# Four-layer Fourier network with attention and experts: the inverse stage's pointwise product on four 64x64 tiles, with a layer-alternating layout of the stored pixels

**Trace summary.** One profiled execution on the slowest core, in us unless ns is written; L12 is line 12 of the kernel. 1 busy time (PEld: TensorE's weight loads), 2 busy tenths in 40 slices (PEclk: granted clock), 3 DMA queues, 4 the chain that ended last, 5 costly groups with the idle time before them and its releaser, 6 DMA issues. The chain is left out here.

```text
span 3080.4 us, 65084 instructions
## 1 busy us (share of the span) xinstructions
PE 2629.7 (85%) x27131; PEld 1694.6 (55%) x27131; DVE 1577.3 (51%) x2552; ACT 1567.5 (51%) x2659; POOL 191.7 (6%) x237
## 2 busy tenths in 40 slices
PE   7559998978899899669998977899799577882999
PEld 4556665648566566566665657566422156642444
DVE  3136666752466677326666752466500376746443
ACT  1213336742456677225566753355499567851333
POOL 0000000000000000000000000000000222220443
PEclk9779999988899999889999998899899888995999
DMA  7845448966899799669988967799665200001432
GB/s 241 246 127 172 168 164 311 322 192 172 252 294 291 273 328 308 140 187 288 295 283 299 322 203 179 233 291 296 221 225 178 51 1 1 1 1 40 94 88 63
DMA packets 243649, 603.67 MB, mean 196 GB/s; under 512 B 28415, under 2 KB 108991, under 8 KB 241087
## 3 DMA queue, kind: packets, MB, share of 16 engines
q1 hardware_dynamic: 243359, 599.51, 62.7%
HBM read 396.12 MB, written 203.93 MB: 195 GB/s over the span
## 5 line engine op out<-in xcount | busy, mean ns | idle before, releaser
L604 ACT ACTIVATE work<-P,small 128x512 f32<-128x512 f32 x512 | 323.8, 683 | 536.0 <-PE P L477 499.3
L371 PE MATMUL P<-cst,work 128*128 128x128 f32 (+1 forms) x3760 | 547.3, 285 | 48.9 <-ACT work L626 13.7
L371 PEld LDWEIGHTS P<-cst,work 128*128 128x128 f32 (+1 forms) x3760 | 410.4, 143 | 206.6 <-issue 157.6
L426 PE MATMUL P<-W,work 128*64 128x64 f32 x4096 | 283.6, 307 | 129.9 <-ACT work L575 129.5
L472 PE MATMUL P<-work,wbd 128*128 128x512 f32 x768 | 371.5, 606 | 0.0
L477 PEld LDWEIGHTS P<-cst,ATs 64*128 64x128 f32 x4096 | 248.4, 187 | 194.1 <-issue 194.1
L426 PEld LDWEIGHTS P<-W,work 128*64 128x64 f32 x4096 | 282.0, 239 | 132.4 <-issue 98.7
L738 DVE COPY ATs<-P 128x512 f32<-128x512 f32 x256 | 177.0, 692 | 327.5 <-PE P L371 327.5
L750 DVE BATCH_NORM_STATS2 W<-work 128x6 f32<-128x512 f32 x512 | 327.1, 680 | 19.8 <-ACT work L604 19.2
L477 PE MATMUL P<-cst,ATs 64*128 64x128 f32 x4096 | 297.5, 285 | 0.0
L780 DVE COPY work<-P 128x512 f32<-128x512 f32 x384 | 247.1, 684 | 73.0 <-PE P L371 72.9
(11 more groups left out here) (166 smaller groups left out, 3031.2 us busy)
## 6 DMA issues: line engine op xcount, KB each, us to landing
work<-z_d SPq DMA_DIRECT2D x384, 512.0 KB, 6.0
z_d<-work SPq DMA_DIRECT2D x256, 512.0 KB, 4.0
W<-in_wmix SPq DMA_DIRECT2D x96, 512.0 KB, 6.8
X_d<-work SPq DMA_DIRECT2D x128, 256.0 KB, 5.0
work<-X_d SPq DMA_DIRECT2D x32, 1024.0 KB, 12.4
G_d<-work SPq DMA_DIRECT2D x128, 256.0 KB, 3.3
work<-G_d SPq DMA_DIRECT2D x256, 128.0 KB, 5.4
hz<-z_d SPq DMA_DIRECT2D x64, 512.0 KB, 4.6
```

The costliest lines, as they stand in the source:

```text
L371: return nc.tensor.matmul(out, in_, ident[0:n, 0:n], start=True, stop=True, is_transpose=True)
L426: last = nc.tensor.matmul(P[n % 8][f * 64:f * 64 + 64, i * 64:i * 64 + 64], xm[:, :, x * 4 + y], W[:, 4 * (c + f) + y, x * 64:x * 64 + 64] ...
L604: nc.scalar.activation(y[:, h], P[4 + 2 * (a.q % 2) + h][:, :].rearrange("p (j n) -> p j n", n=128), ACT.Identity, bias=bias0 if first els ...
```

**Old kernel.**

| what | value |
|---|---|
| time, three runs | 3084.08, 3089.99, 3083.77 us (median 3084.08) |
| profiled execution: its own time, its span | 3082.53 us, 3080.4 us |
| mean granted TensorE clock | 0.926 |
| busy, share of the span | PE 85%, PEld 55%, DVE 51%, ACT 51%, POOL 6% |
| 300 to 400 us, inverse stage of layer 0 | PE 100.00 us, DVE 63.16, ACT 31.94, DMA share 0.50, 170 GB/s |
| 900 to 1000 us, inverse stage of layer 1 | PE 100.00 us, DVE 63.18, ACT 58.85, DMA share 0.94, 293 GB/s |
| 1700 to 1800 us, forward stage of layer 3 | PE 100.00 us, DVE 75.38, ACT 74.21, DMA share 0.96, 324 GB/s |

**Task.**

```python
def _spectral_conv(h, w1, w2):
    xf = jnp.fft.rfft2(h)
    top = jnp.einsum('bixy,ioxy->boxy', xf[:, :, :M1, :M2], w1)
    bot = jnp.einsum('bixy,ioxy->boxy', xf[:, :, -M1:, :M2], w2)
    of = jnp.zeros(xf.shape, dtype=xf.dtype)
    of = of.at[:, :, :M1, :M2].set(top)
    of = of.at[:, :, -M1:, :M2].set(bot)
    return jnp.fft.irfft2(of, s=(h.shape[-2], h.shape[-1]))
...
h = jnp.einsum('bhwi,ic->bhwc', x, fc0_w) + fc0_b
h = h.transpose(0, 3, 1, 2)
for l in range(LAYERS):
    sc = _spectral_conv(h, w1r[l] + 1j * w1i[l], w2r[l] + 1j * w2i[l])
    pw = jnp.einsum('bihw,oi->bohw', h, pw_w[l]) + pw_b[l][None, :, None, None]
    y = sc + pw
    mean = y.mean(axis=(0, 2, 3), keepdims=True)
    var = y.var(axis=(0, 2, 3), keepdims=True)
    y = (y - mean) * jax.lax.rsqrt(var + EPS)
    y = y * gamma[l][None, :, None, None] + beta[l][None, :, None, None]
    h = jax.nn.gelu(y, approximate=False)
```

**Modification.** The pointwise product of a step becomes four matmuls of 64x64 tiles with 512 columns, one for each half of the rows and of the columns of the array. A stored pixel array holds an image on each half of the partitions in one layer and half of the rows of both images in the next: a layer reads one form and writes the other. The first inverse transform therefore takes all 16 columns of half the rows (or of one image) per group, as 32 matmuls of 64 columns in place of 16 of 128, and its constants and the copy out of PSUM are ordered accordingly. In layer 0 the three input channels lie on partitions 0 to 2 and 64 to 66. Outputs are collected in two buffers of 2048 columns instead of two of 1024, and stored as two transfers after every second step. The mixed spectra are asked for four steps earlier. The forward stage reads the two forms with other access patterns.

```diff
-    i1 = np.kron(np.eye(2), np.block([[c.T, s.T], [-s.T, c.T]]))
+
+    i1 = np.block([[c.T, s.T], [-s.T, c.T]]).reshape(2 * KY, 2, 2, SIDE // 2).transpose(0, 2, 1, 3).reshape(2 * KY, 128)
+    i1 = np.kron(np.eye(2), i1)
...
-        wc6 = sb("wc6", [96, 128])
+        wc6 = sb("wc6", [128, 128])
+        fcp = sb("fcp", [128, 128])
...
-        ybuf = [part(16384, 1024), part(17408, 1024)]
+        ybuf = [part(12288, 2048), part(16384, 2048)]
...
+        z_y = z_d.rearrange("(t u) p (x k n) -> t u x k p n", u=2, x=2, k=2)
...
+        def image_half(l, x, w):
+
+            return (x, w) if l % 2 == 0 else (w, x)
+        QCOL = (0, 2, 1, 3)
...
+        def ychunk(a, h):
+
+            o = h * 1024 + a.q % 2 * 512
+            return ybuf[a.q // 2][:, o:o + 512]
...
+                def load_mixed(n):
+                    for v in range(2):
+                        for h in range(2):
+                            sp.dma_start(Gt[n.par][v * 64:v * 64 + 64, h * 512:h * 512 + 512], G_s[h, n.t, n.par, v]).then_inc(gl[n.par], 16)
+                load_mixed(At(0, 0, 0, 0))
...
-                    if q == 0 and a.ok:
-                        wait(sp, "pI1", l * 32 + a.pair * 2 - 2)
-                        for v in range(2):
-                            for h in range(2):
-                                sp.dma_start(Gt[u][v * 64:v * 64 + 64, h * 512:h * 512 + 512], G_s[h, a.t, u, v]).then_inc(gl[u], 16)
+                    n = At(t, u, q, -4)
+                    if q == 0 and n.ok:
+                        wait(sp, "pI1", l * 32 + n.pair * 2 - 2)
+                        load_mixed(n)
...
-                    if b.ok:
+                    if b.ok and b.q % 2 == 1:
 
                         sp.wait_ge(S["eY"], l * 128 + b.s * 2 + 2)
-                        sp.dma_start(z_q[b.t, b.par, :, b.q], ybuf[b.q % 2]).then_inc(yst[b.q % 2], 16)
+                        for x in range(2):
+                            sp.dma_start(z_y[b.t, b.par, x, b.q // 2], ybuf[b.q // 2][:, x * 1024:x * 1024 + 1024]).then_inc(yst[b.q // 2], 16)
                     if not a.ok:
                         return
-                    wait(sp, "pY", l * 128 + a.s * 2 - 14)
-                    o = slice(q * 1024, q * 1024 + 1024)
+                    if a.pair >= 2:
+                        sp.wait_ge(S["pY"], l * 128 + (a.pair - 2) * 8 + q // 2 * 4 + 4)
+                    o = slice(QCOL[q] * 1024, QCOL[q] * 1024 + 1024)
                     if first:
-                        sp.dma_start(zbuf[u][0:6, o], x6_q[a.t, u, :, q]).then_inc(zl[u][q], 16)
+                        for h in range(2):
+                            sp.dma_start(zbuf[u][h * 64:h * 64 + 3, o], x6_q[a.t, u, h, :, QCOL[q]]).then_inc(zl[u][q], 16)
                     else:
-                        sp.dma_start(zbuf[u][:, o], z_q[a.t, u, :, q]).then_inc(zl[u][q], 16)
+                        sp.dma_start(zbuf[u][:, o], z_q[a.t, u, :, QCOL[q]]).then_inc(zl[u][q], 16)
...
-                rows, pw = (96, wc6) if first else (128, wbd)
+                pw = wc6 if first else wbd
...
-                        for i in range(4):
-                            m = 2 * a.q + i
-                            for h in range(2):
+                        for m in range(8):
+                            for w in range(2):
+                                image, half = image_half(l, a.q // 2, w)
                                 for v in range(2):
-                                    o, x = slice(v * 64, v * 64 + 64), h * 512 + m * 64
-                                    last = nc.tensor.matmul(P[v][h * 64:h * 64 + 64, i * 128:i * 128 + 128], Gt[a.par][o, x:x + 64], i1c[o, v * 128:v * 128 + 128], start=True, stop=True)
+                                    o, x, k = slice(v * 64, v * 64 + 64), image * 512 + m * 64, v * 128 + half * 64
+                                    last = nc.tensor.matmul(P[v][w * 64:w * 64 + 64, m * 64:m * 64 + 64], Gt[a.par][o, x:x + 64], i1c[o, k:k + 64], start=True, stop=True)
                         last.then_inc(S["pI1"], 1)
                     a = At(t, u, q, 6)
                     if a.ok:
                         if first:
-                            pe.wait_ge(zl[a.par][a.q], a.t * 16 + 16)
+                            pe.wait_ge(zl[a.par][a.q // 2 * 2], a.t * 32 + 32)
+                            pe.wait_ge(zl[a.par][a.q // 2 * 2 + 1], a.t * 32 + 32)
                         else:
-                            pe.wait_ge(S["z_gelu_c"], (l - 1) * 64 + a.s + 1)
+                            pe.wait_ge(S["z_gelu_c"], (l - 1) * 64 + a.pair * 4 + a.q // 2 * 2 + 2)
                         wait(pe, "eY", l * 128 + a.s * 2 - 2)
                         banks = P[4 + 2 * (a.q % 2):6 + 2 * (a.q % 2)]
-                        z = zbuf[a.par][0:rows, a.q * 1024:a.q * 1024 + 1024].rearrange("p (j s n) -> p s j n", s=2, n=128)
-                        for s in range(2):
-                            nc.tensor.matmul(banks[s][:, :].rearrange("p (j n) -> p j n", n=128), pw[0:rows, :], z[:, s], start=True, stop=False)
+                        for w in range(2):
+                            for x in range(2):
+                                o, n = slice(x * 64, x * 64 + 64), w * 2048 + a.q * 512
+                                nc.tensor.matmul(banks[x][w * 64:w * 64 + 64, :], pw[o, o], zbuf[a.par][o, n:n + 512], start=True, stop=False)
                         pe.wait_ge(S["eT3"], l * 64 + a.s + 1)
                         for j in range(4):
-                            for s in range(2):
-                                o = slice(s * 64, s * 64 + 64)
-                                last = nc.tensor.matmul(banks[s][:, j * 128:j * 128 + 128], ATs[o, a.q % 2, j * 128:j * 128 + 128], i2c[o, s * 128:s * 128 + 128], start=False, stop=j == 3)
+                            for x in range(2):
+                                o = slice(x * 64, x * 64 + 64)
+                                last = nc.tensor.matmul(banks[x][:, j * 128:j * 128 + 128], ATs[o, a.q % 2, j * 128:j * 128 + 128], i2c[o, x * 128:x * 128 + 128], start=False, stop=j == 3)
...
+                                if l % 2 == 0:
+                                    src = hTq[a.s % 2][rows, :].rearrange("p (i c) -> p i c", c=128)[:, :, g * 32:g * 32 + 32]
+                                    out = P[2 + r][g * 32:g * 32 + 32, o:o + 256].rearrange("p (i c) -> p i c", c=32)
+                                else:
+                                    src = hTq[a.s % 2][rows, :].rearrange("p (i h c) -> p i h c", h=2, c=64)[:, :, :, g * 16:g * 16 + 16]
+                                    out = P[2 + r][g * 32:g * 32 + 32, o:o + 256].rearrange("p (i h c) -> p i h c", h=2, c=16)
+                                last = nc.tensor.matmul(out, f1s[rows, :], src, start=True, stop=True)
...
-                    z = zbuf[c.par][:, c.q * 1024:c.q * 1024 + 1024]
+                    z = zbuf[c.par][:, QCOL[c.q] * 1024:QCOL[c.q] * 1024 + 1024]
                     if c.ok and not first:
-                        wait(act, zl[c.par][c.q], l * 128 + c.t * 16 + 16)
+                        wait(act, zl[c.par][c.q], 256 + (l - 1) * 128 + c.t * 16 + 16)
                         nc.scalar.activation(z, z, ACT.Gelu, bias=bbi, scale=bsc).then_inc(S["z_gelu_c"], 1)
                     a = At(t, u, q, 6)
                     if a.ok:
-                        y = ybuf[a.q % 2].rearrange("p (j s n) -> p s j n", s=2, n=128)
                         for h in range(2):
                             act.wait_ge(S["pY"], l * 128 + a.s * 2 + h + 1)
-                            if h == 0:
-
-                                wait(act, yst[a.q % 2], stores_waited(l, a))
-                                wait(act, "eS", l * 128 + a.s * 2 - 2)
-                            nc.scalar.activation(y[:, h], P[4 + 2 * (a.q % 2) + h][:, :].rearrange("p (j n) -> p j n", n=128), ACT.Identity, bias=bias0 if first else pwb_c).then_inc(S["eY"], 1)
+                            if h == 0 and a.pair >= 1:
+
+                                if a.q % 2 == 0:
+                                    act.wait_ge(yst[a.q // 2], (l * 16 + a.pair) * 32)
+                                act.wait_ge(S["eS"], l * 128 + a.s * 2 - 6)
+                            nc.scalar.activation(ychunk(a, h), P[4 + 2 * (a.q % 2) + h][:, :], ACT.Identity, bias=bias0 if first else pwb_c).then_inc(S["eY"], 1)
...
+                        order = "p (b c r h i) -> p r h c b i" if l % 2 == 0 else "p (b c r h i) -> p r c h b i"
                         for r in range(2):
-                            nc.scalar.activation(Ax[a.par].rearrange("p (b c r h i) -> p r h c b i", c=2, r=2, h=2, i=16)[:, r, h],
+                            nc.scalar.activation(Ax[a.par].rearrange(order, c=2, r=2, h=2, i=16)[:, r, h],
                                                  P[2 + r][:, :].rearrange("p (i c b) -> p c b i", i=16, c=2), ACT.Copy).then_inc(S["eF1"], 1)
                     a = At(t, u, q, 12)
```

(38 more changed lines are left out.)

**Outcome.** New time over old: 0.9477, so faster.

The changed kernel takes 2924.51 us (median of four runs, 2918.32 to 2931.55) against 3085.23 us of the kernel before (four runs beside it, 3083.77 to 3089.99): ratio 0.9477, interval 0.9453 to 0.9501, 161 us less where 56 were forecast.

The account below looks back on a forecast made before the run. TensorE was taken to bound the inverse stages, with transfers the next limit in layers 1 to 3. Gains of 22 us (layer 0), 29 (layers 1 to 3) and 5 (load, buffers) sum to 56: 3028 us, range 2965 to 3062.

Parts of the forecast that it names:

- TensorE as the bound of the inverse stages: Inverse stages: TensorE sets the pace, 16.06 us a pair of steps, 1028 us for the 64 pairs of four layers.
- The product at 1.04 us a step instead of 1.92: Pointwise product: about 3.7 tiles run together, eight records take about 1.04 us instead of 1.92, 3.5 us less a pair.
- The charge of 2.1 us a pair for doubled weight loads: First inverse transform: twice the matmuls, each with its weight load, cost 1.03 us more, twice a pair, 2.1 us.
- Transfers as the next bound in layers 1 to 3: Inverse stages, layers 1 to 3: at DMA share 0.94 a pair stops near 15.5 us, gaining 48 x 0.6 = 29 us.
- The earlier load and the deeper buffers as a term of 5 us: Inverse stages' transfers: earlier load of the mixed spectra and deeper output buffers may give 5 us.
- The way to a slower kernel, 77 ns for a first-transform record of 64 columns as in the mixing stage: First inverse transform: 64 records take 4.9 us instead of 1.03, kernel 3360 us; chance of slower by over 0.2%: 0.08.

**Why the gain was three times the forecast.**

**Four tiles at once carry the gain, and they need the mixed spectra loaded a pair ahead.** The kernel went from 3085.23 to 2924.51 us, because the pointwise product of a step fell from 1.92 and 1.81 us to 0.97 and 1.02 with four 64x64 tiles at work. With the product's matmuls taken over all 128 rows, so that only two tiles run side by side and all else stays, it took 3105.33 us; with only the load of the mixed spectra put back by four steps it took 3103.50 us. Neither gains much alone: the transfer side without the tiles (deeper output buffers, stores in pairs, the earlier load) gave 3081.00 us against 3089.56 of the kernel before, run beside it. Two steps of the forecast failed, the charge for weight loads and the limit set by transfers, and a third, small term was undersized.

**TensorE as the bound of the inverse stages: right.** It was put at 16.06 us a pair before (of its rows two were taken as equal that differ: the second product of a pair of steps takes 1.81 us and not 1.92, the transposes ahead of a first transform 0.59 and not 0.49; this cancels in the sum). The four stages took 262.7 to 266.2 us for 16 pairs and the pipeline's filling. All of the gain lies in them: 163.4 us less, with 5.9 us more in the forward and mixing stages between.

**The product at 1.04 us a step instead of 1.92: right.** The eight records take 0.97 to 1.02 us from start to start, 3.5 us less a pair, as forecast. The count of tiles side by side is the reason and not their size: 64x64 tiles in the old layout, where only the two on the diagonal can be used, took 1.87 us and left the kernel at 3082.20 us.

**The charge of 2.1 us a pair for doubled weight loads: wrong, and the first half of the miss.** I took the load time as a sum that doubles with the count. In the changed kernel 64 loads and matmuls of 64 columns take 0.98 us where 32 of 128 columns took 1.03, and with this cut alone made in the kernel before, the time was 3091.99 us against 3089.56, 0.3 to 6 us more instead of 132. Loads for different tiles overlapped with each other as the matmuls did: in the changed kernel a load record lasts 135 ns (median), and 64 of them fit in 1.02 us. So the 0.86 us of loading that the trace before showed for 32 loads was no lower bound. The Trainium skill, TensorEngine Tiling (Array Packing), Key Properties, says that different tiles can load weights and multiply in parallel; the trace agrees, with 0.98 us for 64 loads and matmuls. A pair on TensorE came down by 3.4 us and not by 1.4. Layer 0, where nothing else interferes, gained 53.6 us instead of 22: (16.06 - 12.66) x 16 = 54.

**Transfers as the next bound in layers 1 to 3: the mechanism right, its size wrong, and the second half of the miss.** It was put at 15.5 us a pair, from a DMA share of 0.94 (15.1 us of a pair's 16.06) taken as nearly all that the queues can do. They reached 336 to 345 GB/s at a share of 1.00 to 1.01, where 0.94 had gone with 293 GB/s, and a pair took 13.8 to 14.3 us. That they are the bound is shown: with three quarters of the stored bytes left out in those layers, their stages of 227 to 231 us fell to 210, the length of layer 0's, and the kernel took 2865.67 us. Layers 1 to 3 gained 109.8 us where 29 were forecast. The rate that the forward stage held before (324 GB/s) would have been the better guide: 4.7 MB a pair (293 GB/s x 16.06 us) at 324 GB/s are 14.5 us.

**The earlier load and the deeper buffers as a term of 5 us: too small.** In the kernel before the whole transfer side was worth some 9 us. In the faster kernel the load's timing decides: with it back at its old place the kernel lost 179 us. The change asks for the load 19.8 us ahead of its need. At the old place SyncE asks for it 9.8 us ahead in the kernel before, and only 6.1 us ahead once TensorE is quicker, while in the pair traced it was there 10.5 us after it was asked for. TensorE then stands 4.4 us, and the granted clock falls to 0.55, near the lower level, for the next work, whose product takes 1.86 instead of 0.97 us. The three stages of 227 to 231 us grew to 287 to 289; layer 0, with half the transfers, stayed at 210. The Trainium skill, TensorE: Matmul & The Clock Gate, HAM oscillation, describes the same pattern, each burst of matmuls starting at the low clock after its wait for data; the trace agrees, with 0.55 after the idle stretch of 4.4 us.

**The way to a slower kernel, 77 ns for a first-transform record of 64 columns as in the mixing stage: did not happen.** They came every 15 ns (0.98 us for 64). The mixing matmuls use all 128 rows and load their weights with a stride; which of these makes them that much slower was not tried.

Left open: what the deeper output buffers do in the faster kernel (they were never taken away there), why the transfer side alone gains 9 us where TensorE has no gap, and where the 2 us more in each forward and mixing stage come from.

**What to carry to other kernels.**

If matmuls of 64 rows by 64 columns are possible at all, lay the data out so that all four tiles have work: here two filled tiles were worth nothing over the full array, and four nearly halved the product's time. When the bounding engine gets faster, work out every load's lead time again at the new pace (here it would have fallen from 9.8 to 6.1 us) before trusting the sum, and change the prefetch with it. For a transfer bound start from the highest rate that the kernel shows in another stage rather than from the busy share: here that gives 14.5 us a pair, the share gave 15.5, and 13.8 to 14.3 were measured.

**What the runs showed of the hardware that was not expected.**

- A short wait costs more than itself: with the mixed spectra loaded late, idle stretches of some 4 us, one in most pairs, brought the granted clock to 0.55 behind them. Layer 1's stage took 62 us more than with the load in time (289.3 against 227.2); some 40 of them were idle time and some 21 the same work done more slowly.
- The DMA share did not tell how much room was left: 0.84 went with 250 GB/s when the stores were cut to a quarter (256 columns a row), 0.92 to 0.94 with 293, and 1.00 with 336.
- Two column tiles with all 128 rows ran side by side as well as two diagonal ones: 1.87 us for eight records of 512 columns in both.
- The four transposes take 0.49 us up to a following 128x128 matmul (before the change), and 0.59 when 64x64 or 128x64 tiles follow. The 64 records of the first transform take 0.98 us up to a following 64x64 product, and 1.09 up to one of 128x64 or 128x128. The Trainium skill, TensorEngine Tiling (Array Packing), Key Properties, says that a change of tiling mode drains TensorE; these 0.10 and 0.11 us agree with that.
